# A third layer with the target terms as a product column, row maxima on GpSimd, and the aggregation of statistics behind the leaky logits

## The diff under test

The target column of the product is kept: ScalarE copies source and target terms together into `e_ends`, and TensorE transposes the broadcast target column into a row on every partition. The vector `dst_rep` and its three-pass product go. The three operations on the row maxima move from VectorE to GpSimd as four. TensorE, ScalarE and VectorE do their parts of a step in another order, and the weighted sum comes one step later. The aggregation of the normalization's statistics, `dve_moments`, is split from `dve_stats`; in the third layer the leaky logits come between. In the other layers it is called right after. The fourth layer is opened one step later on TensorE, ScalarE and GpSimd.

```diff
-OPENED_AFTER = {..., (2, B - 1): [-2], (2, B): [-1]}
+OPENED_AFTER = {..., (2, B): [-2], (2, B + 1): [-1]}
...
                 last.then_inc(self.s["y_stats"], 1)
+
+            def dve_moments(self, dve, g):
+
                 dve.wait_ge(self.s["y_stats"], g.count(1, 1))
...
             def gpsimd(self, pool):
+                def row_max(g):
+                    pool.wait_ge(S["max_ready"], g.count(1, 1))
+                    pool.wait_ge(S["e_ends_ready"], g.count(1, 1))
+                    wait(pool, S["row_max"], g.count(4))
+                    part(pool)
+                    nc.gpsimd.tensor_tensor(node_max[:, 0, :], maxes[:, g.par, 0:NT], e_ends[:, g.par, :, 0], ALU.add
+                                            ).then_inc(S["row_max"], 1)
+                    pool.wait_ge(S["row_max"], g.count(4, 1))
+                    wait(pool, S["exp_ready"], g.count())
+                    part(pool)
+                    nc.gpsimd.tensor_scalar(node_max[:, 1, :], node_max[:, 0, :], 0.0, -1.0, ALU.max, ALU.mult
+                                            ).then_inc(S["row_max"], 1)
+                    nc.gpsimd.tensor_scalar(node_max[:, 3, :], node_max[:, 0, :], 0.0, -NEG_SLOPE, ALU.min, ALU.mult
+                                            ).then_inc(S["row_max"], 1)
+                    pool.wait_ge(S["row_max"], g.count(4, 3))
+                    nc.gpsimd.tensor_tensor(node_max[:, 2, :], node_max[:, 1, :], node_max[:, 3, :], ALU.add
+                                            ).then_inc(S["row_max"], 1)
                 def step(g):
+                    if g.has(0):
+                        row_max(g)
                     if g.has(-2):
                         self.pool_rstd(pool, g + -2)
                         self.pool_shift(pool, g + -2)
...
                 def dst_rows(g):
-                    pe.wait_ge(S["xt_high"], g.count(1, 1))
-                    pe.wait_ge(S["xt_low"], g.count(1, 1))
+                    pe.wait_ge(S["e_ends_ready"], g.count(1, 1))
...
-                    three_pass(ps[:, 1, 0:N],
-                               [([dst_rep[p][:, kt, :] for p in (0, 1)], [self.xt(g)[p][:, kt, :] for p in (0, 1)])
-                                for kt in range(DT)]).then_inc(S["dst_ps"], 1)
+                    for mt in range(NT):
+                        last = nc.tensor.transpose(ps[:, 1, mt * P:(mt + 1) * P],
+                                                   e_ends[:, g.par, mt, 1:2].to_broadcast([P, P]), ident[:])
+                    last.then_inc(S["dst_ps"], 1)
...
                 def step(g):  # TensorE
+                    if g.has(-2):
+                        weighted_sum(g + -2, 0)
+                        weighted_sum(g + -2, 1)
+                    if g.has(0):
+                        dst_rows(g)
+                    if g.has(2):
+                        self.pe_transpose_x(pe, g + 2)
                     if g.has(-1):
                         transpose_probs(g + -1)
-                    if g.has(2):
-                        self.pe_transpose_x(pe, g + 2)
                     if g.has(1):
-                        dst_rows(g + 1)
                         wh(g + 1)
-                    if g.has(-1):
-                        weighted_sum(g + -1)
...
                 def step(g):  # ScalarE
                     if g.has(0):
                         wh_copy(g)
+                    if g.has(-3) and not g.is_number(B + 1) and not g.is_number(B + 2):
+                        self.act_normalize(act, g + -3)
+                    if g.has(0):
+                        source_sum(g)
                     if g.has(2):
                         self.act_xt_high(act, g + 2, S["wh_ps"])
+                    if g.has(1):
+                        e_ends_copy(g + 1)
                     if g.has(0):
                         exps(g)
-                    if g.has(-3) and not g.is_number(B + 1) and not g.is_number(B + 2):
-                        self.act_normalize(act, g + -3)
-                    if g.has(1):
-                        e_src_copy(g + 1)
-                        source_sum(g + 1)
...
                 def step(g):  # VectorE
-                    if g.has(0):
-                        source_max(g)
                     if g.has(-2):
                         y_sum(g + -2)
                     if g.has(0):
-                        row_max(g)
+                        masked_max(g)
+                    if g.has(-1):
+                        raw_recip(g + -1)
+                        pt_copy(g + -1)
+                    if g.has(-2) and not g.is_number(B + 1):
+                        self.dve_stats(dve, g + -2)
+                    if g.has(0):
                         leaky(g)
-                        negated_max(g)
+                    if g.has(-2) and not g.is_number(B + 1):
+                        self.dve_moments(dve, g + -2)
                     if g.has(-1):
-                        pt_copy(g + -1)
-                        raw_recip(g + -1)
+                        guarded_recip(g + -1)
                     if g.has(2):
                         self.dve_xt_low(dve, g + 2)
-                    if g.has(1):
-                        masked_max(g + 1)
-                    if g.has(-1):
-                        guarded_recip(g + -1)
-                    if g.has(-2) and not g.is_number(B + 1):
-                        self.dve_stats(dve, g + -2)
```

More of the change, by code:

```diff
@@ L101, in run_layers @@
                 steps[L + 1](Graph(-1, opens + 2))
-OPENED_AFTER = {(0, B - 1): [-2], (0, B): [-1], (1, B - 1): [-2], (1, B): [-1], (2, B - 1): [-2], (2, B): [-1]}
+OPENED_AFTER = {(0, B - 1): [-2], (0, B): [-1], (1, B - 1): [-2], (1, B): [-1], (2, B): [-2], (2, B + 1): [-1]}
 ALL_STORED_BEFORE = [PREPARED_BEFORE, 1, 2, 1]
@@ L134, in graph_layers_kernel @@
         w2 = [sb(f"w2_{p}", [P, DT, WE], F32R) for p in "hl"]
-        dst_rep = [sb(f"dst_rep_{p}", [P, DT, P], F32R) for p in "hl"]
         bias_q = {L: sb(f"bias_q{L}", [P, DT]) for L in (1, 3)}
@@ L164, in graph_layers_kernel @@
         y_out = sb("y_out", [P, 2, NT * D])
-        node_max = sb("node_max", [P, 3, NT])
-        e_src = sb("e_src", [P, 2, NT])
+        node_max = sb("node_max", [P, 4, NT])
+        e_ends = sb("e_ends", [P, 2, NT, 2])
         neg_mean = sb("neg_mean", [P, NT])
@@ L306, in graph_layers_kernel @@
         for dt in range(DT):
-            columns.append((w2[HIGH][:, dt, D:WE], w2[LOW][:, dt, D:WE], va[:, dt:dt + 1], WE - D))
-            columns.append((dst_rep[HIGH][:, dt, :], dst_rep[LOW][:, dt, :], va[:, 2 + dt:3 + dt], P))
+            for end in range(2):
+                column = slice(D + end, D + end + 1)
+                columns.append((w2[HIGH][:, dt, column], w2[LOW][:, dt, column],
+                                va[:, 2 * end + dt:2 * end + dt + 1], 1))
         def prep_gpsimd(pool):
@@ L1013, in step @@
                     if g.is_number(-1):
-                        for name in (["mi_scaled"] if self.L == 1 else ["wh_ready", "e_src_ready"]):
+                        for name in (["mi_scaled"] if self.L == 1 else ["wh_ready", "e_ends_ready"]):
                             pe.wait_ge(layers[self.L - 1].s[name], B)
@@ L1243, in last_graphs @@
                         self.dve_stats(dve, g + -3)
+                        self.dve_moments(dve, g + -3)
                         y_sum(g + -2)
@@ L1273, in step @@
                         layers[self.L - 1].dve_stats(dve, Graph(B // 2 - 1, 1))
+                        layers[self.L - 1].dve_moments(dve, Graph(B // 2 - 1, 1))
                     if now:
@@ L1300, in __init__ @@
             def __init__(self, L):
-                super().__init__(L, ["dst_ps", "max_ready", "wh_ps", "e_src_ready", "wh_ready", "src_max",
-                                     "row_max", "neg_max_ready", "summed", "logits_ready", "exp_ready",
+                super().__init__(L, ["dst_ps", "max_ready", "wh_ps", "e_ends_ready", "wh_ready", "row_max",
+                                     "summed", "logits_ready", "exp_ready",
                                      "pt_ps", "pt_ready", "recip_raw", "recip_ready",
@@ L1318, in gpsimd @@
             def gpsimd(self, pool):
+                S = self.s
+                def row_max(g):
[15 more added lines that the diff above has]
+                                            ).then_inc(S["row_max"], 1)
                 def step(g):
+                    if g.has(0):
+                        row_max(g)
                     if g.has(-2):
@@ L1347, in wh @@
                         pe.wait_ge(layers[1].s["copied_by_act"], H // 2 * B)
+                    pe.wait_ge(S["xt_high"], g.count(1, 1))
+                    pe.wait_ge(S["xt_low"], g.count(1, 1))
                     wait(pe, S["wh_ready"], g.count())
+                    wait(pe, S["e_ends_ready"], g.count())
                     for nt in range(NT):
@@ L1364, in transpose_probs, with weighted_sum @@
                     last.then_inc(S["pt_ps"], 1)
[L1366 to L1377, removed]
```

(41 more changed lines are left out.)

## What the kernel has to compute

```python
Wh = jnp.einsum('bnd,de->bne', x, W)
e_src = jnp.einsum('bnd,d->bn', Wh, a_src)
e_dst = jnp.einsum('bnd,d->bn', Wh, a_dst)
logits = e_src[:, :, None] + e_dst[:, None, :]
logits = jnp.where(logits >= 0, logits, NEG_SLOPE * logits)
logits = jnp.where(mask, -jnp.inf, logits)
attn = jax.nn.softmax(logits, axis=-1)
attn = jnp.nan_to_num(attn, nan=0.0)
out = jnp.einsum('bnm,bmd->bnd', attn, Wh)
x = _layernorm(x + out, axis=-1)
```

## The kernel as it stood

| | before |
|---|---|
| median of 3 runs | 1295.22 us (1295.17 to 1295.64) |
| profiled execution | 1295.32 us, span 1293.5 us |
| busy of the span, whole kernel | PE 98%, VectorE 81%, ScalarE 82%, GpSimd 64% |
| busy from 700 to 780 us (third layer) | PE 77.85, VectorE 72.36, ScalarE 63.74, GpSimd 26.55 us |
| granted TensorE clock, whole kernel | 0.998 of full speed |

### Its profile

How to read it: one execution, slowest core, us unless ns; L and a number is a source line. 1 busy time by engine, 2 the same in 40 slices (tenths; PEclk the granted TensorE clock), 3 DMA queues, 4 the chain that set the end, 5 groups by cost and what they waited for, 6 DMA issues and landing times.

```text
span 1293.5 us, 42260 instructions
## 1 busy us (share of the span) xinstructions
PE 1263.2 (98%) x12875; PEld 1092.2 (84%) x12875; DVE 1049.1 (81%) x3844; ACT 1056.4 (82%) x3184; POOL 821.9 (64%) x1160
## 2 busy tenths in 40 slices
PE   7999999999999999999999999999999999999997
PEld 6888888888888888888788888888888888888885
DVE  5888878888888888888789999788888888888886
ACT  3544479999999999999778777799999999999985
POOL 3665556777677777777533333567777777777774
PEclk9999999999999999999999999999999999999999
DMA  6333310001100010000122222101100011001100
GB/s 177 101 103 114 106 74 34 35 34 41 41 32 32 38 40 35 32 32 35 50 99 97 105 105 90 50 26 43 42 33 32 32 41 41 32 32 41 41 18 34
DMA packets 50753, 71.94 MB, mean 56 GB/s; under 512 B 6000, under 2 KB 26096, under 8 KB 50672
## 3 DMA queue, kind: packets, MB, share of 16 engines
q1 hardware_dynamic: 50672, 70.93, 15.4%
HBM read 12.20 MB, written 8.39 MB: 16 GB/s over the span
## 4 chain that ended last, share of the span: by engine, by line
PE 85%; DVE 8%; issue 3%; DMA 1%; ACT 1%; DVEq 1%; POOL 1%; SPq 0%; POOLq 0%; ACTq 0%
PE ps L265 39%; PE ps L958 20%; PE ps L975 10%; PE ps L939 9%; PE ps L530 3%; PE ps L992 2%; DVE probs L1456 1%; DVE stats L573 1%; DVE probs_t L1467 1%; DVE probs_t L1513 1%; PE ps L1374 1%; DMA x_in<-in_x 1%; ACT probs L1098 0%; DVE mean_var L582 0%; POOL y_out L604 0%
## 5 line engine op out<-in xcount | busy, mean ns | idle before, releaser
L1098 ACT ACTIVATE probs<-probs,neg_max 128x256 f32<-128x256 f32 x1024 | 509.5, 501 | 40.2 <-DVE neg_max L1185 40.2
L1185 DVE CUSTOM_DVE_ANT_0 probs<-ps,mask 128x256 f32<-128x256 f32 x1024 | 384.9, 418 | 102.0 <-PE ps L939 96.7
L958 PE MATMUL ps<-ident,probs 128*128 128x128 f32 x2048 | 321.7, 280 | 7.3 <-ACT probs_t L1108 3.1
L958 PEld LDWEIGHTS ps<-ident,probs 128*128 128x128 f32 x2048 | 226.1, 141 | 79.1 <-DVE probs_t L1195 36.2
L1195 DVE COPY probs_t<-ps 128x512 f32<-128x512 f32 x256 | 176.6, 690 | 56.5 <-PE ps L958 56.3
L591 POOL TENSOR_SCALAR var_eps<-mean_var 128x2 f32<-128x2 f32 x126 | 24.1, 191 | 290.1 <-DVE mean_var L582 290.0
L1098 ACT ACTIVATION_READ_ACCUMULATOR probs<-probs,neg_max 128x1 f32 x1024 | 195.6, 191 | 0.0
L1108 ACT ACTIVATE probs_t<-ps 128x512 f32<-128x512 f32 x256 | 151.9, 593 | 31.5 <-PE ps L958 31.3
L604 POOL TENSOR_SCALAR y_out<-y_sb,mean_var,rstd 128x256 f32<-128x256 f32 x122 | 148.4, 1220 | 0.3 <-POOL rstd L596 0.2
L975 PE MATMUL ps<-probs_t,v_sb 128*32 128x256 f32 x2048 | 137.9, 387 | 1.8 <-ACT probs_t L1108 1.8
L839 POOL TENSOR_SCALAR recip_rep<-recip,defined 128x256 f32<-128x256 f32 x128 | 59.6, 476 | 74.5 <-DVE recip L1200 74.3
(11 more groups left out here) (199 smaller groups left out, 3813.1 us busy)
## 6 DMA issues: line engine op xcount, KB each, us to landing
x_res<-y_out SPq DMA_DIRECT2D x96, 256.0 KB, 2.3
x_in<-x_res SPq DMA_DIRECT2D x96, 256.0 KB, 2.3
x_in<-in_x SPq DMA_DIRECT2D x32, 256.0 KB, 2.8
out_y<-y_out SPq DMA_DIRECT2D x32, 256.0 KB, 2.1
x_res<-in_L_gnn_W SPq DMA_DIRECT2D x3, 256.0 KB, 3.2
x_res<-in_L_gnn_Wq SPq DMA_DIRECT2D x2, 256.0 KB, 4.4
x_res<-in_L_gnn_Wk SPq DMA_DIRECT2D x2, 256.0 KB, 4.8
x_res<-in_L_gnn_Wv SPq DMA_DIRECT2D x2, 256.0 KB, 5.2
```

The lines of the kernel that those rows point to most:

```text
L958: last = nc.tensor.transpose(ps[:, bank, kt * N + qt * P:kt * N + (qt + 1) * P], probs[:, h, qt, kt * P:(kt + 1) * P], ident[:])
L1098: last = nc.scalar.activation(probs[:, h, qt, :], probs[:, h, qt, :], ACT.Exp, bias=neg_max[:, g.par, j:j + 1], scale=-1.0, accum_out=sums ...
L1185: last = nc.vector.tensor_tensor_reduce(probs[:, h, qt, :], ps[:, BANK_S + h % HG, qt * N:(qt + 1) * N], mask[:, qt, :], -SCALE, HIGHEST, ...
```

## On the chip

The kernel now needs 0.58% less time.

The kernel after the change takes 1287.70 us (median of 4 runs, 1287.47 to 1288.63) beside 1295.43 us before (4 runs): 7.7 us less, a ratio of 0.9942 with a 95% interval of 0.9924 to 0.9959. The profiled execution took 1287.73 us, its span is 1285.9 us.

What follows compares the result with a forecast made beforehand. VectorE bounded the third layer at 5.12 us a graph; afterwards a ring of about 4.75 us would. Saving 0.37 us over some 28 graphs, 10 us, less about 1 us at the fourth layer, gave 1286 us, range 1274 to 1297 us.

Steps and rivals of the forecast that it cites:

- The ring as the new period: Third layer: source sums, leaky logits, aggregation, GpSimd's inverse deviation and normalization set the period, about 4.75 us a graph.
- GpSimd's small operations at their short size: Third layer: GpSimd's part runs after the leaky logits, so it takes about 1.5 us with gaps.
- The gain of a steady graph: Third layer: 0.37 us a graph over some 28 graphs, 10 us.
- the three tiny operations on the row maxima: Third layer: leaving VectorE's step, their pitch of about 0.35 us helps bring VectorE to about 4.4 us.
- the removed product of TensorE: Third layer: six products of 0.11 us become two transposes, so the matrix engine falls from about 4.74 to 4.3 us.
- The gaps: Third layer, VectorE: the change can hide the alternate step's 0.5 us of issue gaps.
- the wait of 0.19 us between statistics and aggregation: Third layer, VectorE: the change takes this wait of 0.19 us out of its step.
- opening the fourth layer later: Fourth layer's start: opening one step later on three engines may give back about 1 us.

## Afterwards

### Why the prediction was right, and where its reasons were not

**The main cause** of the 7.7 us is the new order of the steps together with the aggregation behind the leaky logits, and not the two reliefs, the row maxima taken off VectorE and the product taken off TensorE. With the row maxima put back on VectorE and 0.44 us of idle transposes put back on TensorE in every step, the kernel took 1288.03 us, the changed kernel 1287.70 us, the kernel before 1295.0 us beside them. With the aggregation called right after the statistics as well, so that the order alone was left, it took 1291.93 us: of the gain, 3.1 us came with the order, 3.9 us more with the aggregation's place, and what the reliefs added cannot be told from nothing. This holds for the reliefs on top of the new order; what they would gain in the old order was not run. From the first to the 32nd weighted sum a graph takes 5.01 us before, 4.83 us with the order alone, 4.72 us with the aggregation behind the logits, and 4.65 us with the two reliefs. On 31 graphs that is 5.6, 3.5 and 2.1 us, 11.3 us in all; the last part was lost again at the layer's start (below).

**The ring as the new period: right.** The prediction said that source sums, leaky logits, aggregation, GpSimd's inverse deviation and shift, and the normalization close a ring of about 4.75 us a graph. It is 4.65 us. In the one turn read, its stretches took 0.93 us (source sums to logits), 0.61 us (to the aggregation), 0.43 us (to GpSimd), 1.65 us (to the normalization) and 1.00 us (to the next source sums), where the prediction's sum has 1.05, 0.6, 0.45, 1.6 and 1.0 us. One more GpSimd operation in it, which delayed the shift by 0.15 us, made every graph 0.14 us longer and the kernel 1292.90 us. It also took GpSimd's small operations at their short size, and the shift's mean was 194 ns after the change. The gain of a steady graph was forecast at 0.37 us and came to 5.12 - 4.66 = 0.46 us.

**The ring is not the only bound.** With the aggregation called right after the statistics, ahead of the leaky logits, the ring was shorter, and the kernel still took 1291.83 us: VectorE waits 0.19 us for its own statistics, the leaky logits start 0.36 us after the statistics' end instead of 0.12 to 0.19 us, and the exponentials and the weighted sum follow them, for which VectorE waits in turn (4.9 us in 10 of 19 graphs). So a chain through VectorE, ScalarE and TensorE is about as long as the ring. With the work put back, the bounds are as close: the ring's turn of 4.62 us, VectorE's own work with the row maxima, about 4.65 us (4.72 us a graph less 0.07 us of waits), and TensorE's 4.71 us with the added transposes lie within 0.1 us of each other. So one relief taken back alone costs 0.06 to 0.08 us a graph, and two of them together cost no more than one.

**The reliefs: the step that failed.** The prediction counted the three tiny operations on the row maxima, at 0.35 us of VectorE's step, and the removed product of TensorE among what sets the period free. In the new order the three cost 0.08 us a graph, and 0.44 us more on TensorE cost 0.06 us. Their pitch was large before because of where they stood: one of them stood right ahead of the residual sums, at the turn of the loop. What the order removed was that place, and 0.49 us of issue gaps in every second step, against which a wait of 0.20 us for the weighted sum stands with the order alone. The gaps (0.5 us in every second step) and the wait of 0.19 us between statistics and aggregation were in the prediction too, beside the reliefs and of like size; with the place of the small operation they are what carried the gain.

**The start of the third layer: not seen.** The prediction allowed 1 us for opening the fourth layer later; there nothing was lost (484.6 us from the last weighted sum to the end before, 483.3 us after). Instead the third layer's first weighted sum came 3.66 us later after the second layer's end. GpSimd is then still normalizing the last graph of the second layer, and the row maxima queue behind it: TensorE waits 2.20 us for the first exponentials, and its granted clock falls to 0.59 of full speed, so mostly the 1.2 GHz level, for 4 us. With the row maxima on VectorE, and the same order, the start was 2.2 us shorter, and with the idle transposes as well 2.6 us (the granted clock from 640 to 664 us was 0.93 without them and 1.00 with them). So moving the row maxima to GpSimd gave 0.08 us a graph, about 2.4 us, and took back as much at the start. The other 1.0 us of the start is left with the order, in which the target rows wait for a copy of ScalarE; this was read from the trace and not tried by itself.

**The time.** 1286 us was forecast and 1287.70 us measured: a steady gain that was 1.3 us larger than forecast (11.3 us instead of 10 us), less 3.7 us at the layer's start instead of 1 us at the next one's. That the time came within 2 us is in part luck: the larger gain and the start that was not foreseen have opposite signs. The profiled execution also lost 1.3 us in the first layer, whose steps are unchanged, and gained 1.3 us behind the third.

### What to carry to other kernels

Before work is moved to another engine to relieve a full one, look at where it stands: a small operation right behind a result that it needs, or at a loop's turn, cost its wait and its gap here, and a new place between independent work may give as much as a new engine. When several engines lie within a tenth of a microsecond of each other, undoing one part alone says little about its worth; undo parts together, and ask of a moved operation what its new engine has still to do at a layer's boundary.

### What the runs showed of the hardware

VectorE's leaky logits, which read two tensors from SBUF, hold up GpSimd's small operations: the first of the shift's chain takes 0.19 us beside other work and 0.44 to 0.51 us when it starts under the logits, and the shift itself took 0.72 us there before, from 728.42 to 729.14 us, beside these logits:

```profile
728.41 0.68 DVE L1502 SCALAR_TENSOR_TENSOR probs<-probs 128x512 f32<-128x512 f32 x1
```

The Trainium skill, "SBUF — State Buffer", section "SBUF: two separate sides", says that the two engines share a pair of ports as an exclusive lock, which a VectorE instruction with two SBUF inputs takes for its whole length against a GpSimd instruction that reads SBUF. By that, the traces agree: with the aggregation right after the statistics, the logits that began at 713.81 us ended at 714.49 us, and the operation that began at 714.08 us ended 0.05 us later; before, the shift ended 0.05 us after the logits of the row above.

VectorE's wait for the result of its own instruction just before, the aggregation's for the statistics, cost 0.18 or 0.19 us in the steady part of the third layer, before and in both runs that put the aggregation back, and nothing with the leaky logits of about 0.7 us between. The Trainium skill, "VectorE: DVE Perf Modes", section "The DRAIN you can't avoid", reports that a semaphore after each of a row of copies cost nothing extra. That is another pair of instructions; for this one the wait had its cost, and the measurement decides.

The granted clock fell around a wait of TensorE also in the first layer. Before, TensorE waited 3.49 us for an input and the clock stayed at 1.00 from 10 to 26 us; after the change it waited 3.68 us and the clock was 0.79 over the same stretch, half speed (the 1.2 GHz level) from 16 to 20 us. The same four transposes start at 25.87 us before and at 27.18 us after: 1.3 us of the profiled execution, in a layer whose steps are unchanged. Whether the change has a part in it is not shown. The six other runs with the new order have 0.79 or 0.89 over this stretch; of the kernel before there is one trace, with a mean clock of 0.998 for the whole kernel, and its other executions had 0.995 to 0.998.
